# State-space stage: first rows loaded ahead of the parameters, GpSimd held for the memsets alone, diagonal weights built behind the first statistics

### What does this kernel compute?

```python
h = _layernorm(x, axis=-1) * (1 + ca) + sa
x = x + ga * _L1_attn_ref(h, ...)

def _L1_attn_ref(x, W_in, conv_w, conv_b, W_x, W_dt, b_dt, log_A, D_param, W_out, ln_w, ln_b):
    residual = x
    xn = (x - mu) / jnp.sqrt(var + 1e-05) * ln_w + ln_b
    x_inner, z = jnp.split(xn @ W_in.T, 2, axis=-1)
    # depthwise causal convolution of 4 taps over the tokens
    xc = jax.lax.conv_general_dilated(xc, conv_w, ..., feature_group_count=Dn) + conv_b
    u = silu(xc)
    dt_low, B_ssm, C_ssm = jnp.split(u @ W_x.T, [DT_RANK, DT_RANK + D_STATE], axis=-1)
    dt = jnp.clip(jax.nn.softplus(dt_low @ W_dt.T + b_dt) + DT_MIN, DT_MIN, DT_MAX)
    A = -jnp.exp(log_A)
    def step(h, inp):
        h = jnp.exp(dt_t[:, :, None] * A) * h + (dt_t * u_t)[:, :, None] * B_t[:, None, :]
        return (h, jnp.einsum('bdn,bn->bd', h, C_t))
    y = (y + u * D_param) * silu(z)
    return y @ W_out.T + residual
```

### What does the change do?

The loads of parameters are issued by SyncE behind the load of the first chunk. GpSimd waits for the six memsets alone. TensorE and ScalarE no longer wait for `set_up` at their beginning: TensorE does ahead of the first convolution, ScalarE ahead of the first step size and of the first decay. ScalarE's exponential of log_A comes behind the first normalisation of chunk 0. VectorE's copies and diagonals come in slot 8 of the first step, behind the statistics of slot 6. What is computed, and the number of operations and of loads, stay.

```diff
--- before.py
+++ after.py
@@ -1315,7 +1315,7 @@
         decay, eye, diag, cdiag = sb("decay", [P, MD, NS]), sb("eye", [P, QB]), sb("diag", [P, MD, QB]), sb("cdiag", [P, MD, TAPS, P])
         y, dA, pC, pf = ps("y", [P, NQB, CH]), ps("dA", [P, 2, CH]), ps("C", [P, CH]), ps("f", [P, CH])
 
-        w_in, const, set_up, x_in, e_in, m_in = sem("w_in"), sem("const"), sem("set_up"), sem("x_in"), sem("e_in"), [sem("m_in0"), sem("m_in1")]
+        w_in, const, grown, set_up, x_in, e_in, m_in = sem("w_in"), sem("const"), sem("grown"), sem("set_up"), sem("x_in"), sem("e_in"), [sem("m_in0"), sem("m_in1")]
         g_in = [sem("g_in0"), sem("g_in1")]
         stat, rs_step, rs, xn1, h_mul, h1_d, xn2, h1_st, passed = (
             sem(n) for n in ("stat", "rs_step", "rs", "xn1", "h_mul", "h1", "xn2", "h1_st", "passed"))
@@ -1359,14 +1359,15 @@
 
         @block.sync
         def _(sp):
-            with nc.allow_non_contiguous_dma(reason="a few thousand elements, once"):
-                sp.dma_start(ln_w[:, :, :], A["L1_attn_ln_w"].rearrange("(k p o) -> p k o", p=P, o=1)).then_inc(w_in, 16)
-                sp.dma_start(ln_b[:, :, :], A["L1_attn_ln_b"].rearrange("(k p o) -> p k o", p=P, o=1)).then_inc(w_in, 16)
-                sp.dma_start(conv_w[:, :, :], A["L1_attn_conv_w"].rearrange("(m p) o j -> p m (o j)", p=P)).then_inc(w_in, 16)
-                sp.dma_start(conv_b[:, :, :], A["L1_attn_conv_b"].rearrange("(m p o) -> p m o", p=P, o=1)).then_inc(w_in, 16)
-                sp.dma_start(b_dt[:, :, :], A["L1_attn_b_dt"].rearrange("(m p o) -> p m o", p=P, o=1)).then_inc(w_in, 16)
-                sp.dma_start(Dp[:, :, :], A["L1_attn_D_param"].rearrange("(m p o) -> p m o", p=P, o=1)).then_inc(w_in, 16)
-                sp.dma_start(decay[:, :, :], A["L1_attn_log_A"].rearrange("(m p) n -> p m n", p=P)).then_inc(w_in, 16)
+            def parameters():
+                with nc.allow_non_contiguous_dma(reason="a few thousand elements, once"):
+                    sp.dma_start(ln_w[:, :, :], A["L1_attn_ln_w"].rearrange("(k p o) -> p k o", p=P, o=1)).then_inc(w_in, 16)
+                    sp.dma_start(ln_b[:, :, :], A["L1_attn_ln_b"].rearrange("(k p o) -> p k o", p=P, o=1)).then_inc(w_in, 16)
+                    sp.dma_start(conv_w[:, :, :], A["L1_attn_conv_w"].rearrange("(m p) o j -> p m (o j)", p=P)).then_inc(w_in, 16)
+                    sp.dma_start(conv_b[:, :, :], A["L1_attn_conv_b"].rearrange("(m p o) -> p m o", p=P, o=1)).then_inc(w_in, 16)
+                    sp.dma_start(b_dt[:, :, :], A["L1_attn_b_dt"].rearrange("(m p o) -> p m o", p=P, o=1)).then_inc(w_in, 16)
+                    sp.dma_start(Dp[:, :, :], A["L1_attn_D_param"].rearrange("(m p o) -> p m o", p=P, o=1)).then_inc(w_in, 16)
+                    sp.dma_start(decay[:, :, :], A["L1_attn_log_A"].rearrange("(m p) n -> p m n", p=P)).then_inc(w_in, 16)
 
             def tokens(at):
                 return bass.ds(at.times(CH), CH)
@@ -1396,6 +1397,8 @@
                 f, q, c, e = roles(at, is_front, s)
                 if f is not None:
                     load(f)
+                if s == 0:
+                    parameters()
                 spread_next(c, 2)
                 spread_next(c, 3)
                 spread_next(c, 4)
@@ -1430,7 +1433,6 @@
 
         @block.tensor
         def _(pe):
-            pe.wait_ge(set_up, 1)
 
             def spread_c(c, n):
 
@@ -1518,6 +1520,8 @@
 
             def convolve(q, m):
 
+                if q.base == 0 and q.k == 0 and m == 0:
+                    pe.wait_ge(set_up, 1)
                 wait(pe, act_read, q.times(NF, IN + m + 1))
                 wait(pe, carried, q.times(1, 1))
                 p = bank(q, CV + m)
@@ -1549,11 +1553,15 @@
 
         @block.scalar
         def _(act):
-            act.wait_ge(w_in, 16 * 7)
-            act.activation(decay[:, :, :], decay[:, :, :], ACT.Exp).then_inc(const, 1)
-            act.wait_ge(set_up, 1)
+
+            def decays(f):
+                if f.base == 0 and f.k == 0:
+                    act.wait_ge(w_in, 16 * 7)
+                    act.activation(decay[:, :, :], decay[:, :, :], ACT.Exp).then_inc(grown, 1)
 
             def step_decay(c, n, m):
+                if c.base == 0 and c.k == 0 and n == 0 and m == 0:
+                    act.wait_ge(set_up, 1)
                 if n == 0 and m == 0:
                     wait(act, dt_d, c.times(1, 1))
                 wait(act, scanned, c.times(NS * MD, MD * n + m - 1))
@@ -1691,7 +1701,7 @@
                 ({0: last_gate},
                  {0: lambda q: inner(q, 1), 1: lambda q: inner(q, 2), 2: lambda q: inner(q, 3), 8: take_x, 9: lambda q: below(q, 1), 10: lambda q: below(q, 3), 11: step_size,
                   13: lambda q: gate(q, 1), 14: lambda q: gate(q, 3)},
-                 {4: lambda f: normalise(f, 0, (2, 3)), 11: lambda f: normalise(f, 1, (1,)), 12: lambda f: normalise(f, 1, (3,)), 14: carry, 15: lambda f: turned(f, 1)}),
+                 {4: lambda f: normalise(f, 0, (2, 3)), 5: decays, 11: lambda f: normalise(f, 1, (1,)), 12: lambda f: normalise(f, 1, (3,)), 14: carry, 15: lambda f: turned(f, 1)}),
                 last_two,
                 ({},
                  {2: lambda q: convolved(q, 0), 3: lambda q: convolved(q, 1),
@@ -1702,7 +1712,7 @@
 
         @block.gpsimd
         def _(pool):
-            pool.wait_ge(set_up, 1)
+            pool.wait_ge(const, 6)
 
             def weigh(c, n):
                 j = POOL_C.index(n)
@@ -1778,20 +1788,25 @@
         def _(dve):
             for t, value in ((half, -0.5), (eps, EPS), (minus, -1.0), (sixteen, 16.0), (growth, GROWTH), (v_max, V_MAX)):
                 dve.memset(t[:, :], value).then_inc(const, 1)
-            for i in range(3):
-                dve.tensor_copy(pick[32 * i:32 * i + 32, :], K["ident_bf"][0:32, 0:32]).then_inc(const, 1)
-            for i in range(NQB):
-                dve.tensor_copy(eye[i * QB:(i + 1) * QB, :], K["ident"][0:QB, 0:QB]).then_inc(const, 1)
-            dve.wait_ge(w_in, 16 * 7)
-            dve.wait_ge(const, 10 + NQB)
-            dve.tensor_scalar(b_dt[:, :, :], b_dt[:, :, :], -1.0, V_MAX, ALU.mult, ALU.add).then_inc(const, 1)
-            for m in range(MD):
-                dve.tensor_scalar(diag[:, m, :], eye[:, :], Dp[:, m, :], None, ALU.mult).then_inc(const, 1)
-                for j in range(TAPS):
-                    dve.tensor_scalar(cdiag[:, m, j, :], K["ident"][:, :], conv_w[:, m, j:j + 1], None, ALU.mult).then_inc(const, 1)
-            dve.wait_ge(const, 11 + NQB + MD * (1 + TAPS))
-            dve.tensor_scalar(decay[:, :, :], decay[:, :, :], -1.0, None, ALU.mult).then_inc(set_up, 1)
-            dve.wait_ge(set_up, 1)
+
+            def weights(f):
+                if f.base or f.k:
+                    return
+                for i in range(3):
+                    dve.tensor_copy(pick[32 * i:32 * i + 32, :], K["ident_bf"][0:32, 0:32]).then_inc(const, 1)
+                for i in range(NQB):
+                    dve.tensor_copy(eye[i * QB:(i + 1) * QB, :], K["ident"][0:QB, 0:QB]).then_inc(const, 1)
+                dve.wait_ge(w_in, 16 * 7)
+                dve.wait_ge(const, 9 + NQB)
+                dve.tensor_scalar(b_dt[:, :, :], b_dt[:, :, :], -1.0, V_MAX, ALU.mult, ALU.add).then_inc(const, 1)
+                for m in range(MD):
+                    dve.tensor_scalar(diag[:, m, :], eye[:, :], Dp[:, m, :], None, ALU.mult).then_inc(const, 1)
+                    for j in range(TAPS):
+                        dve.tensor_scalar(cdiag[:, m, j, :], K["ident"][:, :], conv_w[:, m, j:j + 1], None, ALU.mult).then_inc(const, 1)
+                dve.wait_ge(const, 10 + NQB + MD * (1 + TAPS))
+                dve.wait_ge(grown, 1)
+                dve.tensor_scalar(decay[:, :, :], decay[:, :, :], -1.0, None, ALU.mult).then_inc(set_up, 1)
+                dve.wait_ge(set_up, 1)
 
             def scan(c, e, n):
                 if c is None:
@@ -1872,7 +1887,7 @@
             run(dve, scan, weigh_before,
                 ({1: gate_y, 6: lambda e: gate_out(e, 0), 11: lambda e: gate_out(e, 1)},
                  {9: split_rest, 12: split_lo},
-                 {4: modulate, 6: stats, 13: clear}))
+                 {4: modulate, 6: stats, 8: weights, 13: clear}))
     release(nc, sems)
 
 
```

### What did one profiled run look like?

How to read it: one execution, slowest core, us unless ns; L and a number is a source line. 1 busy time by engine, 2 the same in 40 slices (tenths; PEclk the granted TensorE clock), 3 DMA queues, 4 the chain that set the end, 5 groups by cost and what they waited for, 6 DMA issues and landing times. The chain is left out here.

```text
span 4120.7 us, 61159 instructions
## 1 busy us (share of the span) xinstructions
PE 3310.0 (80%) x21708; PEld 1528.5 (37%) x21708; DVE 3544.2 (86%) x5829; ACT 2318.5 (56%) x4302; POOL 2624.8 (64%) x2459
## 2 busy tenths in 40 slices
PE   5979999999994999999666877777777777776467
PEld 2633333333332555555322322322232222322166
DVE  5768888888854999999459999999999999999967
ACT  5626666666673344444356666666666666666422
POOL 1102322323231888888369999999999999998723
PEclk8979999999996999999888888888888888887689
DMA  4894555565623111111111222212222222221132
GB/s 140 283 190 63 79 80 82 81 86 73 89 32 86 35 44 45 44 47 31 30 49 58 65 64 65 61 47 68 69 65 64 65 68 60 68 56 54 42 95 85
DMA packets 274957, 299.58 MB, mean 73 GB/s; under 512 B 35583, under 2 KB 205686, under 8 KB 274646
## 3 DMA queue, kind: packets, MB, share of 16 engines
q1 hardware_dynamic: 274654, 295.68, 31.6%
HBM read 210.22 MB, written 84.51 MB: 72 GB/s over the span
## 5 line engine op out<-in xcount | busy, mean ns | idle before, releaser
L1725 POOL TENSOR_TENSOR d_dBu<-d_dtu,d_Bn 128x1024 f32<-128x1024 f32 x512 | 1219.0, 2418 | 0.1
L1560 ACT ACTIVATE d_dA<-d_dt,d_decay 128x512 f32<-128x512 f32 x1024 | 690.6, 687 | 398.7 <-DVE d_h L1808 396.6
L750 ACT ACTIVATE b_P<-b_pT 128x512 f32<-128x512 f32 (+1 forms) x1120 | 570.2, 575 | 310.6 <-PE b_pT L656 307.7
L1808 DVE TENSOR_TENSOR_SCAN d_h<-d_dA,d_last_h,d_dBu 128x512 f32<-128x512 f32 x512 | 616.8, 1262 | 15.3 <-ACT d_dA L1560 12.5
L1808 DVE TENSOR_TENSOR_SCAN d_h<-d_dA,d_dBu 128x512 f32<-128x512 f32 x512 | 585.9, 1201 | 40.3 <-ACT d_dA L1560 38.9
L783 DVE CUSTOM_DVE_ANT_0 b_pS<-b_pS,mask_qk 128x512 f32<-128x512 f32 (+1 forms) x768 | 501.6, 687 | 57.6 <-PE b_pS L666 52.5
L628 POOL TENSOR_SCALAR_AFFINE_SELECT b_P<-b_P 128x128 f32<-128x128 f32 (+2 forms) x608 | 193.8, 323 | 524.3 <-ACT b_P L750 512.7
L666 PE MATMUL b_pS<-KS,QS 99*128 99x512 bf16 (+3 forms) x1536 | 473.8, 338 | 34.4 <-PEq L85 21.6
L656 PE MATMUL b_pT<-QS,KS 118*128 118x512 bf16 (+3 forms) x1536 | 449.2, 329 | 3.1 <-ACT b_P L750 2.1
L1815 DVE TENSOR_TENSOR d_h<-d_h,d_C 128x2048 f32<-128x2048 f32 x192 | 433.6, 2258 | 0.7 <-PE d_C L1444 0.7
L1444 PE MATMUL d_C<-d_bc,d_pick 96*128 96x512 bf16 x256 | 115.1, 450 | 389.4 <-DVE d_h L1815 389.4
(11 more groups left out here) (313 smaller groups left out, 5980.4 us busy)
## 6 DMA issues: line engine op xcount, KB each, us to landing
d_Bn<-scratch_bs SPq DMA_DIRECT2D x128, 512.0 KB, 5.0
scratch_parts<-a_part SPq DMA_DIRECT2D x48, 512.0 KB, 4.1
QS<-scratch_parts SPq DMA_DIRECT2D x192, 128.0 KB, 7.3
KS<-scratch_parts SPq DMA_DIRECT2D x192, 128.0 KB, 7.9
scratch_v<-a_v SPq DMA_DIRECT2D x16, 1024.0 KB, 7.6
V<-scratch_v SPq DMA_DIRECT2D x32, 512.0 KB, 11.5
a_x<-in_L_attn_x_dram SPq DMA_DIRECT2D x16, 512.0 KB, 7.7
scratch_o<-b_O SPq DMA_DIRECT2D x16, 512.0 KB, 10.1
```

Of the source, the lines that this page charges most:

```text
L750: act.activation(t[:, heads[0]:heads[-1] + 1, c * CH:c * CH + w], pT[:, place % RING, 0:len(heads) * w].rearrange("p (h w) -> p h w", w=w) ...
L1560: act.activation(dA[:, m % 2, :], dt[:, c.k % 2, m, :], ACT.Exp, scale=decay[:, m, n:n + 1]).then_inc(dA_d, 1)
L1725: pool.tensor_tensor(product(c, n)[:, 2 * j:2 * j + 2, :], dtu[:, c.k % 2, 2 * j:2 * j + 2, :], Bn[:, n // BG % 2, n % BG, :].unsqueeze(1) ...
L1808: dve.tensor_tensor_scan(h[:, n % HS, m, :], dA[:, m % 2, :], product(c, n)[:, m, :], start, ALU.mult, ALU.add).then_inc(scanned, 1)
```

### What were the times without the change?

| | before |
|---|---|
| median of 3 runs | 4118.69 us (4116.69 to 4118.89) |
| profiled execution: its time, span | 4122.41 us, 4120.7 us |
| PE / PEld busy | 3310.0 us (80%) / 1528.5 us (37%) |
| VectorE busy | 3544.2 us (86%) |
| ScalarE busy | 2318.5 us (56%) |
| GpSimd busy | 2624.8 us (64%) |
| DMA | 299.58 MB, mean 73 GB/s |

### What happened to the run time?

Run time stayed within half a per cent, down by 0.15%.

| | before | after |
|---|---|---|
| median of 20 runs | 4117.67 us (4113.45 to 4123.41) | 4111.32 us (4105.53 to 4119.38) |
| ratio after / before | | 0.9985, 95% interval 0.9979 to 0.9991 |
| profiled execution, span | 4120.7 us | 4109.1 us |

A forecast was written before the change was run, and what follows sets the result against it. The prediction took the stage to be bound by one serial chain to the first scan; starting the normalisation 7.2 us earlier gave 4118.7 - 7.2 = 4111.5 us, stated as 4111.4 us, range 4107.5 to 4115.0.

The forecast's parts named there:

- What bounds the stretch: First chunk's way to its first scan: one serial chain bounds the stage, no engine full; 7.2 us come off it.
- x lands last: First normalisation: x, issued at about 2009.62, lands 4.4 us later at about 2014.0, behind GpSimd's scale and bias at 2011.5.
- x might land faster: Set-up loads: without the parameters' small packets ahead, x landing faster could bring the gain over 0.2%; no size given.
- The moved work is hidden: VectorE behind the statistics: diagonals and copies, under 6 us, stay hidden before the first convolution; nothing added for them.
- The way to the other side: TensorE's matmuls over 2041 to 2113: clock 0.50 instead of 0.81, 30 us more, about 4142 us; slower by over 0.2%: 0.03.
- The total: Whole kernel: 4118.7 - 7.2 = 4111.5 us, a gain of 0.17%; 4111.4 us was predicted.

### Why was the prediction right, and which term was off?

**What bounds the stretch: right.** The prediction said that the first chunk's way to its first scan is one serial chain, and that the set-up stands at its head. In the change, the stretch from the stage's first memset to the first normalisation fell from 12.08 to 5.47 us, the stretch from there to the first scan stayed (92.57 and 92.42 us), and the stage ended 6.33 us earlier. The medians of 20 runs differ by 6.35 us (4117.67 and 4111.32 us; ratio 0.9985, interval 0.9979 to 0.9991). That shortened head of the chain is the main cause of the gain. In two kernels that have the change and only repeat VectorE's multiplications behind the statistics, the head took 5.45 and 5.56 us. The rest of the chain kept its length: in seven kernels that differ in the set-up alone, the two compared here among them and the one with five times the multiplications not, the stretch from the first normalisation to the first scan less TensorE's busy time was 36.88 to 37.00 us.

**How the parts share it: they do not add.** The prediction gave one sum for the change as a whole; runs of its parts show how they hang together. With the order of the loads alone changed, every engine still waiting for the set-up, the normalisation began 1.9 us later (13.97 us). With GpSimd alone released, to wait for the memsets, and the exponential on a semaphore of its own, it began 2.6 us earlier (9.44 us). With everything but the order of the loads it began 2.8 us earlier (9.25 us). All parts together gave 6.6 us (5.47 us). The normalisation starts at the latest of three things: x's landing, GpSimd's scale and bias, and the set-up where ScalarE waits for it. Each part alone leaves one of the others as the bound. Early x and early GpSimd with the diagonals in their old place was not run; an estimate from the run with the loads reordered alone, where the set-up ended at 11.8 us, is that ScalarE would have been held to about that time.

**x lands last: right, and its size was the term that was off.** The prediction said that the first normalisation would wait for the landing of the first rows of x, 4.4 us after their issue. It did wait for them, but they took 5.1 us. The 4.4 us was the median of two loads of x in the trace before, which mixed the first load, behind the modulation rows, with a later one that has little beside it and lands in 3.9 us. The first one alone shows in the DMA issues of that trace from 2009 to 2022 us:

```profile
d_x<-scratch_x SPq DMA_DIRECT2D x1, 512.0 KB, 5.0
```

x was issued 0.28 us from the first memset, 0.17 us sooner than forecast, and the normalisation began at 5.47 us; the forecast's 2014.0 us is 4.83 us from the same memset. So the gain there was 6.6 us instead of 7.2. The prediction also thought that x might land faster without the parameters' small packets ahead of it. It did not: x took 5.0 to 5.2 us behind them, in three executions, and 5.1 to 5.2 us ahead of them, in four. With the parameters held back until x had landed, it still took 4.9 us.

The Trainium skill, page "DMA: Bandwidth & Descriptors", section "Anatomy of one DMA — SWDGE (gpsimd) path", splits a DMA of that path into a fixed part of about 2.0 us and a part that grows with the bytes, which it fits at bytes / 436 GB/s. The loads here are issued by SyncE. The 1 KB load at 2.1 us with x landed agrees with the fixed part. By that fit 512 KB alone would be an estimate of 3.2 us; the load of x with little beside it took 3.9 us here and x behind 256 KB of modulation rows 4.9 to 5.2 us, and the measurement decides.

**The moved work is hidden: right, by less than the prediction's argument says.** It set the moved work, the diagonals and copies of under 6 us, against the 29 us to the first convolution, which reads them, and took VectorE as idle until the first scan. It was not: it worked for 10.69 us from the first normalisation to the first scan in the kernel before. The real edge is nearer too: VectorE clears the convolution's first columns behind the diagonals, and ScalarE's first copy of the projection waits for that. The clearing ended 6.3 us ahead of it. With the multiplications for the diagonals written twice, 3.9 us more work, the copy still waited for TensorE alone; with them written five times, 15.6 us more, it began 9.4 us later and waited for the clearing.

**The way to the other side did not come.** The prediction allowed for 30 us more if TensorE's granted clock stayed at its lower level, 0.50, through the fill. It was 0.74 from the first normalisation to the first scan before and after. A smaller effect of the same kind is there: in one execution each of the same seven kernels, this stretch took 89.75 to 92.97 us with TensorE's busy time going from 52.86 to 56.09 us, whatever the set-up had been.

**The total.** 4111.4 us was forecast from a gain of 7.2 us on 4118.69 us, the median of three runs. Twenty runs put before at 4117.67 us, and the gain was 6.35 us. Two deviations, 1.0 us in the base and 0.9 us in the gain, went opposite ways. That the total came within 0.1 us is luck: the interval of the gain alone is 3.7 to 8.6 us.

### What carries over to other kernels?

At a stage's entry list, for the first operation of the chain, each thing that it waits for and the time at which each is ready: the gain of moving one is bounded by the next latest, and a part of the change that is a loss alone (the loads' order, which alone made the first normalisation 1.9 us later) can be what makes the others pay. When work is moved behind the chain, measure its room to the first thing that stands behind it in its engine's program, not to the first reader of its result. For a gain of a few microseconds in a program of thousands, compare times counted from a mark inside the stage, since two profiled executions here stood 5.65 us apart before the stage had begun.

### What did the runs show of the hardware?

- Small loads suffer from a large one more than the other way round. A 1 KB load took 2.1 us with x landed and 4.1 us when issued behind 768 KB in flight; x lost 0.2 us to seven small loads beside it. The issue itself stretched too: SyncE's issues of the fifth and sixth small load took 1.35 and 0.85 us behind the 768 KB, and 0.51 and 0.50 us in the order of before. Whether the small loads waited for the large one or shared the DMA engines with it is not shown.
- The same work of TensorE runs at either level of its clock from one kernel's execution to the next. In the changed kernel the second group of four projection matmuls took 1.96 us at a granted clock of 1.00, the 2.4 GHz level; with the parameters held back until x had landed, the same group took 3.74 us at 0.52. Both came behind 12 matmuls at 0.50 and a wait of 0.78 us. In the kernel with the diagonals built five times TensorE waited 10.19 us ahead of that group, which took 3.75 us at 0.50. As the group was as slow behind the short wait, it is not shown that the long wait made it slow. The granted clock is 0.50, the 1.2 GHz level, in every stretch up to the first normalisation, in which TensorE does nothing.
- Moving the exponential behind the first normalisation moved ScalarE's table load too, which then took 1.28 us there between the two; it cost nothing, because ScalarE's next work was 6 us away. The Trainium skill, page "ScalarE: Activation LUTs", section "What ACT_TABLE_LOAD costs", gives about 1283 ns for the load itself, and the trace agrees.
